# Shared expert tiles: what is loaded ahead, where the shared tiles stand, and which weight loads are skipped

## The chip, the cores and the metric

The kernel runs on one core of one Trainium2 chip. The metric is the device time of one execution in microseconds, lower is better. Before the change three runs gave 1647.45, 1639.26 and 1640.06 us, median 1640.06 us. PE is TensorE's matmul side and PEld its weight load, DVE is VectorE, ACT is ScalarE, POOL is GpSimd, SP is SyncE, which issues most transfers here.

## The reference, cut to what matters

The program is two graph layers and two expert layers in a row on 1250 nodes of 512 features, each with a layer norm and a residual. The change touches only the first expert layer, the two best of eight experts for each node:

```
def _L0_ffn_ref(x, gate_w, w1, w3, w2):
    xf = x.reshape(-1, D)
    gate_logits = xf @ gate_w.T
    weights, indices = jax.lax.top_k(gate_logits, TOP_K)        # TOP_K = 2 of 8
    weights = jax.nn.softmax(weights, axis=-1)
    combine = zeros((N, E)).at[arange(N)[:, None], indices].add(weights)
    for e in range(E):
        h = jax.nn.silu(xf @ w1[e].T) * (xf @ w3[e].T)          # 512 -> 1536, twice
        y = h @ w2[e].T                                         # 1536 -> 512
        out = out + combine[:, e:e + 1] * y

x = x + _L0_gnn_ref(_layernorm(x), edge_index_t)
x = x + _L0_ffn_ref(_layernorm(x)[None], ...)[0]
x = x + _L1_gnn_ref(_layernorm(x), edge_attr_4, edge_attr_8, edge_index, ...)
x = x + _L1_ffn_ref(_layernorm(x)[None], ...)[0]
```

The inputs are drawn with a fixed seed. With them the eight experts get 297, 332, 313, 288, 320, 312, 311 and 327 of the 2500 pairs of node and expert.

## The kernel before, in words

The pairs are sorted by expert into halves of 64 rows (`HALF`). Two halves of one expert make a tile of 128 rows. A half that is left over in an expert shares a tile with a half of another expert. There are 19 tiles with one expert (`ALONE`, numbers 0 to 18) and 4 shared ones (`SHARED`, numbers 19 to 22). `ORDER` puts the shared ones ahead of the tiles that `AHEAD` names, so that their second set of weights has time to come. The weights of one expert are three up chunks (`up[b]`, 128x4096 floats, 2048 KB each) and three down chunks (`down[b]`, 128x2048 floats, 1024 KB each).

A tile with one expert goes through three steps of two engines: ACT copies a piece of weights into a rounded high part (line 1214), DVE makes the low part (line 890), and PE multiplies high by high, high by low and low by high (line 1574). A shared tile needs no split: `shared_up` (line 1596) multiplies 64 rows by one expert's weights and 64 rows by the other's, in chunks 0, 1 and 2, and `shared_down` (line 1612) does the same for the down chunks. Between them `turn_hidden` transposes (line 1565). The order on PE is: up 0, up 1, turn 0, up 2, turn 1, turn the next rows, down 0, turn 2, down 1, down 2.

A shared tile's first set of weights lies where that of every tile lies (the main buffers). Its second set lies in four places that happen to be free: an area of 4096 floats (`xs_at`) for up 0 and then up 2 and down 2, the area of the split weights (`shared_up1`) for up 1, which is free only when the tile before has been multiplied, the area of the split hidden rows (`shared_down1`), and 2048 floats of spare room (`shared_down0`) for down 0.

SP issues all these loads on its one queue in the order of the code (lines 2039 to 2073). While a tile with one expert runs, the main loads of the next tile are issued, each when its chunk has been split. A main load is skipped as a whole if the flag `te_new` is 0, because the next tile has the same expert. After that loop come the loads ahead for a shared tile: up 0 and down 0 of its second set. When the shared tile itself runs, up 1 and down 1 follow as soon as the tile before is done, then up 2 when up 0 has been used, and so on.

The flags and the expert of each tile are worked out on DVE from the counts of the router, in a row of small operations each of which waits for the one before (lines 855 to 876). Then DVE works out slots for the edges of the later graph layer, up to line 582, and only then begins the first tile (line 895).

POOL scatters 320 columns of edge records for the later layer (line 1868) in between: 13 in a tile with one expert, 20 in a shared one. After each tile it adds the tile's result to the node sums in memory (line 1881), twice for a shared tile, and the second waits until the first has landed. After the last tile all node sums are read back (line 2080).

## Time and profile before

| what | value |
|---|---|
| median of three runs | 1640.06 us |
| the profiled execution | 1645.26 us |
| its span, first to last instruction | 1643.3 us |
| PE busy | 1410.8 us, 86% of the span |
| DVE, ACT, POOL busy | 1212.7, 1021.4, 975.2 us |
| mean granted TensorE clock | 0.939 of full speed |
| the expert layer on PE | from 130.15 us to about 837.7 us |

The page gives busy time by engine, the chain of work that ended last, and the costliest groups of instructions. In a row of instructions stand start, duration, engine, line and operation, and in square brackets the idle time of the engine before it with what ended it. A row of a stretch gives the busy time and the count of each engine, the granted clock, the mean busy share of the 16 DMA engines and GB/s. The change touches 4 of the 23 tiles and the loads around them, so the stretches of those four and of the loads before them are what is read.

### The profile page before, as it was taken

How to read it: one execution, taken by the hardware profiler on the slowest of the kernel's cores; microseconds unless marked ns; L12 is line 12 of the kernel's file. 1: busy time of each engine (PE TensorE's matmuls, PEld its weight loads, DVE VectorE, ACT ScalarE, POOL GpSimd, SP SyncE). 2: the span in 40 equal slices, each digit the busy share in tenths (PEclk: the TensorE clock that was granted, in tenths of full speed). 3: DMA queues.
4: the chain of work that ended last, by engine and by line, in shares of the span. 5: the costliest groups of instructions: out<-in, count | busy, mean ns of one | idle time of the engine just before them, and what ended most of it. 6: DMA issues, size and time to landing. Idle time of an engine off the chain costs nothing.

```text
span 1643.3 us, 26197 instructions
## 1 busy us (share of the span) xinstructions
PE 1410.8 (86%) x8774; PEld 846.3 (51%) x8774; DVE 1212.7 (74%) x1636; ACT 1021.4 (62%) x2442; POOL 975.2 (59%) x850
## 2 busy tenths in 40 slices
PE   5848997999799996997977888879887888888998
PEld 3636772788458862885454333333332333335787
DVE  7888980899359961995384888879887888885655
ACT  6356871788258851884345777767776777773443
POOL 4155885588857885688544566667665766662000
PEclk9869998999899997999989999999999999998999
DMA  9255779955977599829945677767776777764421
GB/s 321 114 223 174 253 264 359 360 182 196 378 259 254 167 383 376 311 31 379 343 143 193 212 230 233 233 229 238 231 233 223 232 230 228 230 220 159 137 103 51
DMA packets 96460, 382.70 MB, mean 233 GB/s; under 512 B 24250, under 2 KB 26484, under 8 KB 81355
## 3 DMA queue, kind: packets, MB, share of 16 engines
q1 hardware_dynamic: 50680, 268.63, 42.7%
q0 software_dynamic: 45648, 112.41, 25.0%
q8 instruction: 71, 1.16, 0.3%
q14 instruction: 61, 0.50, 0.1%
HBM read 378.96 MB, written 77.16 MB: 278 GB/s over the span
## 4 chain that ended last, share of the span: by engine, by line
PE 64%; DVE 12%; DMA 6%; ACT 6%; another core or an unknown queue 5%; issue 5%; SPq 1%; POOL 0%; DVEq 0%; ACTq 0%; POOLq 0%
PE pair L1574 28%; PE pair L1724 5%; PE pair L1707 5%; DMA shared_up<-in_w 4%; PE pair L1607 4%; ACT arena L1372 4%; PE pair L1721 4%; DVE arena L1021 3%; PE pair L1810 3%; PE pair L1821 3%; PE pair L1622 3%; PE pair L1674 2%; PE pair L1565 2%; PE pair L1667 2%
## 5 line engine op out<-in xcount | busy, mean ns | idle before, releaser
L1868 POOL DMA_INDIRECT sorted_edges<-arena x320 | 466.9, 1459 | 106.8 <-issue 96.9
L1918 POOL DMA_INDIRECT arena<-node_table,arena x352 | 336.7, 957 | 232.5 <-DVE arena L1021 131.1
L890 DVE TENSOR_TENSOR weights_hl<-arena,weights_hl 128x1024 fp32r<-128x1024 f32 x342 | 405.4, 1223 | 63.2 <-ACT weights_hl L1214 59.5
L1214 ACT ACTIVATE weights_hl<-arena 128x1024 fp32r<-128x1024 f32 x342 | 352.0, 1059 | 46.8 <-PE pair L1574 45.4
L1372 ACT ACTIVATE arena<-arena 128x32 f32<-128x32 bf16 x1408 | 359.3, 343 | 2.1 <-DVE arena L1000 2.1
L1574 PE MATMUL pair<-weights_hl,rows_hl 128*128 128x512 f32 x1368 | 327.4, 397 | 4.5 <-DVE rows_hl L895 1.8
L1021 DVE TENSOR_TENSOR arena<-pair,arena 128x768 f32<-128x768 f32 x352 | 319.2, 949 | 0.0
L1574 PEld LDWEIGHTS pair<-weights_hl,rows_hl 128*128 128x128 f32 x1368 | 253.2, 189 | 70.1 <-DVE weights_hl L890 9.7
L1707 PE MATMUL pair<-arena 64*128 64x512 f32 x704 | 193.1, 628 | 27.8 <-issue 18.7
L1033 DVE SCALAR_TENSOR_TENSOR arena<-arena,pair 128x1024 f32<-128x1024 f32 x88 | 112.6, 1279 | 86.2 <-remote 75.1
L1574 PE MATMUL pair<-weights_hl,hidden_hl 128*128 128x512 f32 x684 | 165.6, 395 | 0.0
L909 DVE TENSOR_TENSOR arena<-pair,arena 128x512 f32<-128x512 f32 x69 | 47.3, 685 | 151.1 <-PE pair L1607 97.3
L1724 PE MATMUL pair<-arena 128*32 128x256 f32 x2112 | 150.8, 423 | 0.0
L1574 PEld LDWEIGHTS pair<-weights_hl,hidden_hl 128*128 128x128 f32 x684 | 124.9, 188 | 25.4
L1607 PE MATMUL pair<-arena 128*64 128x512 f32 x320 | 94.2, 627 | 50.5 <-DMA shared_up<-in_w 50.5
L1252 ACT ACTIVATE arena<-pair 128x512 f32<-128x512 f32 x69 | 41.3, 599 | 151.4 <-PE pair L1607 136.8
L1724 PEld LDWEIGHTS pair<-arena 128*32 128x32 f32 x2112 | 80.1, 121 | 94.8 <-issue 72.4
L1721 PE MATMUL pair<-arena 128*32 128x512 f32 x704 | 103.2, 659 | 20.3 <-DVE arena L1033 17.3
L1707 PEld LDWEIGHTS pair<-arena 64*128 64x128 f32 x704 | 61.1, 188 | 109.6 <-issue 105.4
L1014 DVE TENSOR_TENSOR arena<-pair,arena 128x512 f32<-128x512 f32 (+1 forms) x176 | 97.1, 552 | 26.8 <-DMA arena<-node_table,arena 9.7
L1881 POOL DMA_INDIRECT node_sums<-arena x27 | 48.4, 1793 | 97.2 <-ACT arena L1260 62.7
L1674 PE MATMUL pair<-arena 64*64 64x256 f32 x704 | 61.0, 414 | 49.2 <-ACT arena L1308 32.9
(288 smaller groups left out, 1535.9 us busy)
## 6 DMA issues: line engine op xcount, KB each, us to landing
arena<-in_w SPq DMA_DIRECT2D x77, 2048.0 KB
arena<-in_w SPq DMA_DIRECT2D x77, 1024.0 KB
sums<-arena SPq DMA_DIRECT2D x88, 512.0 KB
shared_up<-in_w SPq DMA_DIRECT2D x4, 2048.0 KB, 16.9
arena<-in_v SPq DMA_DIRECT2D x16, 512.0 KB, 4.2
pair_rows<-arena SPq DMA_DIRECT2D x1, 5934.0 KB
arena<-pair_rows SPq DMA_DIRECT2D x23, 256.0 KB
arena<-node_table,arena POOLq DMA_INDIRECT x352
```

The lines of the kernel that those rows point to most:

```text
L890: v.tensor_tensor(out=part[s][:, 1], in0=by_chunk(n)[4], in1=part[s][:, 0].bitcast(F32), op=ALU.subtract).then_inc(v_low, 1)
L1021: v.tensor_tensor(out=m[:, t, 2:8].rearrange("p (w m) u -> p w m u", w=2), in0=w34.unsqueeze(2).to_broadcast([128, 2, 3, MUL]), in1=rows_i ...
L1033: v.scalar_tensor_tensor(out=run_sum[s % NSUM], in0=run_sum[(s - 1) % NSUM], scalar=g_same[:, s:s + 1], in1=sum_pair[:, :], op0=ALU.mult, ...
L1214: a.activation(out=part[s][:, 0], in_=cols, func=ACT.Copy).then_inc(a_high, 1)
L1372: done = a.activation(out=picks[s % NPICK][:, j, c], in_=hot[s // HOT_STEPS % NHOT][:, :, s % HOT_STEPS, j], func=ACT.Copy, scale=recs[:, ...
L1574: mm = pe.matmul(out=bank[:, :], lhsT=st[:, a], rhs=part[s][:, w, half * 512:(half + 1) * 512], start=begins and (a, w) == (0, 0), stop=en ...
L1607: mm = pe.matmul(out=banks[2 + 2 * s + c][HALF * h:HALF * (h + 1), :], lhsT=xS[:, at:at + HALF], rhs=w[:, k, c], start=k == 0, stop=k == 3 ...
L1707: pe.matmul(out=tp_bank[(i + h) % Q], lhsT=act3[batch % 2][p, k * 128:(k + 1) * 128], rhs=m4_sb[p], start=True, stop=True).then_inc(p_tp, 1)
L1721: mm = pe.matmul(out=bank, lhsT=pick, rhs=m[:, 1:5], start=True, stop=True, skip_group_check=True)
L1724: mm = pe.matmul(out=bank.rearrange("p (b u) -> p b u", b=4)[:, c - 1:4:4 - c], lhsT=pick, rhs=m[:, 0:c + 5:c + 4], start=c == 1, stop=Tru ...
L1868: g.indirect_dma_start(out=sorted_edges, out_offset=bass.IndirectOffsetOnAxis(ap=slot_i[:, j:j + 1], axis=0), in_=er[:, j, :], in_offset=N ...
L1918: g.indirect_dma_start(out=row, out_offset=None, in_=table, in_offset=bass.IndirectOffsetOnAxis(ap=senders[:, i:i + 1], axis=0)).then_inc( ...
```

## The change

Four things change. First, of the second set the first half of up 1 is now loaded ahead in place of down 0. It goes to the spare room, and down 2 follows into the same room when up 1 has been used. The other half of up 1 (`other_up1b`), down 0 and down 1 are loaded when the tile before is done. `shared_up` waits for the two halves of up 1 apart. Second, the shared tiles stand ahead of tiles 4, 8, 13 and 17, before ahead of 4, 9, 14 and 18. Third, the left-over halves are placed in ascending order of experts, and right behind the tiles with one expert that are in use, before in descending order from the end. The main buffers hold the second half's expert, before the first half's. Fourth, the main loads of a shared tile, and of the tile behind it, are skipped if that expert is in place already. Before they were always issued. For this DVE does more small operations.

```diff
-AHEAD = (4, 9, 14, ALONE - 1)
+AHEAD = (4, 8, 13, 17)
...
-        shared_down0, xS, hS = spare(2048), spare(512), [spare(512) for _ in range(2)]
-        up_odd = [w.rearrange("p (k c h) -> p k c h", k=4, c=2) for w in (carve(4096, xs_at), shared_up1)]
-        down_odd = [w.rearrange("p (k d) -> p k d", k=4) for w in (shared_down0, shared_down1, carve(2048, xs_at))]
+        other_spare, xS, hS = spare(2048), spare(512), [spare(512) for _ in range(2)]
+        other_up = [carve(4096, xs_at).rearrange("p (k c h) -> p k c h", k=4, c=2)] + [
+            w.rearrange("p (k c h) -> p k c h", k=2, c=2) for w in (other_spare, other_up1b)]
+        other_down = [w.rearrange("p (k d) -> p k d", k=4) for w in (other_down0, other_down1, other_spare)]
...
+            T.did(v.tensor_scalar(out=over, in0=end_t[:, E0 - 1:E0], scalar1=float(ALONE), scalar2=float(TILE),
+                                  op0=ALU.max, op1=ALU.mult))
+            T.wait()
...
-            for again in [slice(ALONE, NTE, 2)] + [slice(i, i + 1) for i in AHEAD]:
-                T.wait()
-                T.did(v.memset(ap=te_new[:, again], constant=1))
+            for n, i in enumerate(AHEAD):
+                at = ALONE + 2 * n + 1
+                T.wait()
+                T.did(v.tensor_tensor(out=te_new[:, at:at + 1], in0=te[:, at:at + 1], in1=te[:, i - 1:i],
+                                      op=ALU.not_equal))
+                T.wait()
+                T.did(v.tensor_tensor(out=te_new[:, i:i + 1], in0=te[:, i:i + 1], in1=te[:, at:at + 1],
+                                      op=ALU.not_equal))
...
                 if c < 2 and follows_shared(i):
-                    a.wait_ge(*used(ORDER[o - 1], 1))
+                    a.wait_ge(*used(ORDER[o - 1], (1, HB)[c]))
...
-                pe.wait_ge(d_up_odd[s], 16 * (p + 1 if s else 2 * p + b // 2 + 1))
+                pe.wait_ge(d_up_other[s], 16 * (p + 1 if s else 2 * p + b // 2 + 1))
...
                 for k in range(4):
+                    if s and k == 2:
+                        pe.wait_ge(d_up_other[2], 16 * (p + 1))
...
-                        odd = odd_row(p)
-                        load_up_odd(odd, 0)
-                        load_down_odd(odd, 0)
+                        other = other_row(p)
+                        load_other_up(other, 0, 0)
+                        load_other_up(other, 1, 1)
                 elif i >= ALONE:
                     row, new = of_tile(ORDER[o + 1])
-                    odd = odd_row(i)
+                    other = other_row(i)
                     s.wait_ge(*used(ORDER[o - 1], NCH - 1))
-                    load_up_odd(odd, 1)
-                    load_down_odd(odd, 1)
+                    load_other_up(other, 1, 2)
+                    for b in range(2):
+                        load_other_down(other, b)
                     s.wait_ge(*used(i, 0))
-                    load_up_odd(odd, 2)
+                    load_other_up(other, 2, 0)
                     load_up(row, new, 0)
                     s.wait_ge(*used(i, 1))
+                    load_other_down(other, 2)
                     load_up(row, new, 1)
                     s.wait_ge(*used(i, 2))
-                    load_down_odd(odd, 2)
                     load_up(row, new, 2)
```

SP's queue in a shared tile, before. `weights_used` counts the chunks that PE has used, `in_w13` holds the up weights, `in_w2` the down weights; 128x4096 is 2048 KB, 128x2048 is 1024 KB:

```order
L2001 ISA [waits weights_used]
L2001 DMA shared_up1<-in_w13 128x4096
L2005 ISA
L2005 DMA shared_down1<-in_w2 128x2048
L2001 ISA [waits weights_used]
L2001 DMA arena<-in_w13 128x4096
L2009 ISA
L2009 DMA arena<-in_w13 128x4096
L2009 ISA [waits weights_used]
L2009 DMA arena<-in_w13 128x4096
L2005 ISA [waits weights_used]
L2005 DMA arena<-in_w2 128x2048
```

The same place now:

```order
L2026 ISA [waits weights_used]
L2026 DMA other_up1b<-in_w13 128x2048
L2030 ISA
L2030 DMA other_down0<-in_w2 128x2048
L2030 ISA
L2030 DMA other_down1<-in_w2 128x2048
L2026 ISA [waits weights_used]
L2026 DMA arena<-in_w13 128x4096
L2034 ISA
L2034 DMA arena<-in_w13 128x4096
L2030 ISA [waits weights_used]
L2030 DMA arena<-in_w2 128x2048
```

Ahead of the second set's up 2 (the first 128x4096 into arena) stand 3072 KB in both, before as up 1 and down 1, now as half of up 1, down 0 and down 1. Down 2 has moved up, ahead of the next tile's up 1.

PE at up 1 of a shared tile, before. The `up_in` counters are of the main loads, `up_odd_in` and now `up_other_in` of the second set:

```order
L1607 MATMUL pair<-arena 64x512 [waits up_in1,up_odd_in1,hidden_made,rows_high]
L1607 MATMUL pair<-shared_up,arena 64x512
L1607 MATMUL pair<-arena 64x512
L1607 MATMUL pair<-shared_up,arena 64x512
L1607 MATMUL pair<-arena 64x512
```

And now:

```order
L1630 MATMUL pair<-arena 64x512 [waits up_in1,up_other_in1,hidden_made,rows_high]
L1630 MATMUL pair<-arena 64x512 x7
L1630 MATMUL pair<-other_up1b,arena 64x512 [waits up_other_in2]
L1630 MATMUL pair<-arena 64x512
L1630 MATMUL pair<-other_up1b,arena 64x512
```

Of up 1's 16 products 8 now stand ahead of the wait for the load that is issued late.

DVE at the experts and flags of the tiles, before:

```order
L860 TENSOR_TENSOR arena<-arena 128x64 [waits v_turn]
L863 TENSOR_REDUCE arena<-arena 128x8 [waits v_turn]
L865 TENSOR_TENSOR arena<-arena 128x8 [waits v_turn]
L867 TENSOR_SCALAR arena<-arena 128x27 [waits v_turn]
L869 MEMSET arena 128x1 [waits v_turn]
L871 TENSOR_TENSOR arena<-arena 128x26 [waits v_turn]
L874 MEMSET arena 128x4 [waits v_turn]
L874 MEMSET arena 128x1 [waits v_turn] x4
```

And now, where the pair of 889 and 892 stands four times in all:

```order
L866 TENSOR_SCALAR arena<-arena 128x1 [waits v_turn]
L869 TENSOR_SCALAR arena<-arena 128x8 [waits v_turn]
L871 TENSOR_TENSOR arena<-arena 128x64 [waits v_turn]
L874 TENSOR_REDUCE arena<-arena 128x8 [waits v_turn]
L876 SCALAR_TENSOR_TENSOR arena<-arena 128x8 [waits v_turn]
L879 TENSOR_TENSOR arena<-arena 128x8 [waits v_turn]
L881 TENSOR_SCALAR arena<-arena 128x27 [waits v_turn]
L883 MEMSET arena 128x1 [waits v_turn]
L885 TENSOR_TENSOR arena<-arena 128x26 [waits v_turn]
L889 TENSOR_TENSOR arena<-arena 128x1 [waits v_turn]
L892 TENSOR_TENSOR arena<-arena 128x1 [waits v_turn]
```

Five memsets are gone, eight comparisons of one column and three other small operations have come here, and one more stands further up, at `over`.

## Rows read from the trace of the kernel before

**Rows 1.** Waits, in total, times and longest, us: engine, line, waited for.

```profile
PE pair L1607 <- DMA shared_up<-in_w: 50.5, 4, 16.8
```

**Rows 2.** Timeline of PE: up 0, up 1, up 2 of shared tiles.

```profile
243.63 7.09 PE L1607 MATMUL pair<-arena 128*64 128x512 f32 x32
262.77 1.09 PE L1607 MATMUL pair<-arena 128*64 128x512 f32 x1 [12.05 <-DMA shared_up<-in_w]
272.80 7.09 PE L1607 MATMUL pair<-arena 128*64 128x512 f32 x32
...
424.90 7.09 PE L1607 MATMUL pair<-arena 128*64 128x512 f32 x32
...
453.15 7.09 PE L1607 MATMUL pair<-arena 128*64 128x512 f32 x32
...
605.31 7.09 PE L1607 MATMUL pair<-arena 128*64 128x512 f32 x32
...
638.64 7.09 PE L1607 MATMUL pair<-arena 128*64 128x512 f32 x32
...
764.28 7.09 PE L1607 MATMUL pair<-arena 128*64 128x512 f32 x32
...
792.07 7.09 PE L1607 MATMUL pair<-arena 128*64 128x512 f32 x32
```

**Rows 3.** Stretches: busy us by engine, granted clock, DMA share, GB/s.

```profile
217.00:243.60 26.60, 26.60 (x125) 21.40 (x123) 23.57 (x23) 20.41 (x24) 22.33 (x15) 1.00 1.00 366
243.63:277.70 34.07, 22.02 (x93) 7.43 (x94) 1.38 (x2) 2.47 (x4) 26.40 (x22) 0.80 1.02 377
711.10:737.70 26.60, 26.60 (x126) 21.65 (x125) 25.34 (x26) 22.63 (x26) 22.34 (x15) 1.00 0.18 24
```

**Rows 4.** Chain of work that ended last: start, us, what.

```profile
245.18 17.46 DMA shared_up<-in_w
262.77 9.52 PE pair L1607 x32
...
426.43 15.99 DMA shared_up<-in_w
...
606.84 22.25 DMA shared_up<-in_w
```

**Rows 5.** Timeline of SP's queue, the load issued behind up 1.

```profile
245.70 0.33 SPq L2005 DMA_DIRECT2D shared_down<-in_w  x1
```

**Rows 6.** DMA issues of 243.6 to 292 us: KB, us to landing.

```profile
shared_down<-in_w SPq DMA_DIRECT2D x1, 1024.0 KB, 19.5
```

**Rows 7.** DMA issues of the page, the small late loads.

```profile
arena<-in_v SPq DMA_DIRECT2D x16, 512.0 KB, 4.2
```

**Rows 8.** Stretches around a short stall of PE, columns as in rows 3.

```profile
162.00:165.30 3.30, 1.61 (x6) 0.67 (x5) 1.51 (x4) 2.81 (x4) 1.21 (x1) 1.00 0.00 1
165.30:168.70 3.40, 3.27 (x8) 2.59 (x9) 2.35 (x4) 1.77 (x2) 2.79 (x3) 0.50 0.76 130
```

**Rows 9.** Timeline of DVE: experts and flags of tiles, and its first tile work.

```profile
95.51 0.17 DVE L865 TENSOR_TENSOR arena<-arena 128x8 f32<-128x8 f32 x1
95.72 0.38 DVE L867 TENSOR_SCALAR arena<-arena 128x27 f32<-128x27 f32 x1
...
96.52 0.56 DVE L874 MEMSET arena<- 128x4 int32 x5
...
129.41 0.69 DVE L895 TENSOR_TENSOR rows_hl<-pair,rows_hl 128x512 fp32r<-128x512 f32 x1
```

**Rows 10.** Timeline of POOL: the adds to the node sums.

```profile
696.68 1.63 POOL L1881 DMA_INDIRECT node_sums<-arena  x1 [0.30 <-issue]
...
723.27 1.63 POOL L1881 DMA_INDIRECT node_sums<-arena  x1 [0.30 <-issue]
...
812.91 1.63 POOL L1881 DMA_INDIRECT node_sums<-arena  x1 [8.10 <-ACT arena L1260]
820.15 2.34 POOL L1881 DMA_INDIRECT node_sums<-arena  x1 [5.61 <-DMA node_sums<-arena]
```

More of the change, by code:

```diff
@@ L92 @@
               bound_here=2 * NT, not_own=NT, next_tile=E0 * NT,
[L93 removed]
+              next_kind=2 * E0, kind_unit=2 * E0, tile_of=NTE, half_of=2 * SHARED)
 NFIRST = NPAD + NT + 2 * TOP + 1
@@ L351, in program @@
         d_up, d_dn = ([sem(f"{n}_in{b}") for b in range(HB)] for n in ("up", "down"))
-        d_up_odd, d_dn_odd = [sem(f"up_odd_in{i}") for i in range(2)], [sem(f"down_odd_in{i}") for i in range(HB)]
+        d_up_other, d_dn_other = ([sem(f"{n}_other_in{i}") for i in range(HB)] for n in ("up", "down"))
         d_in = [sem(f"rows_in{i}") for i in range(2)]
@@ L829, in vector @@
             T.wait()
-            T.did(v.scalar_tensor_tensor(out=shift_t, in0=base_t[:, E0:], scalar=float(HALF * (HALVES - 1)), in1=limit_t,
-                                         op0=ALU.add, op1=ALU.subtract))
+            T.did(v.tensor_scalar(out=over, in0=end_t[:, E0 - 1:E0], scalar1=float(ALONE), scalar2=float(TILE),
+                                  op0=ALU.max, op1=ALU.mult))
+            T.wait()
+            T.did(v.scalar_tensor_tensor(out=shift_t, in0=base_t[:, E0:], scalar=over, in1=limit_t, op0=ALU.add,
+                                         op1=ALU.subtract))
             T.wait()
@@ L1617, in shared_down @@
                 pe.wait_ge(d_dn[b], 16 * (o + 1))
-                pe.wait_ge(d_dn_odd[b], 16 * (p + 1))
+                pe.wait_ge(d_dn_other[b], 16 * (p + 1))
                 for k in range(4):
-                    for h, w in enumerate((down[b], down_odd[b])):
+                    for h, w in enumerate((other_down[b], down[b])):
                         at = k * 128 + HALF * h
```

55 lines of the change are left out of this document (33 added, 22 removed).

## The prediction

> **What bounds the kernel now.** I read the waits first, in total and by engine. One of them belongs to the shared tiles alone: PE stands still four times, 50.5 us in sum, until the load into shared_up has landed [rows 1]. The timeline of PE puts it into the tile. In the first shared tile up 0 starts at 243.63 us, up 1 should follow at 250.7 and starts at 262.77 behind 12.05 us of idle time, and up 2 starts at 272.80 [rows 2]. So up 2 starts 29.2 us after the tile. In the other three it is 453.15 - 424.90 = 28.25, 638.64 - 605.31 = 33.3 and 792.07 - 764.28 = 27.8 us. Up 0 and up 1 with a transpose would take 7.1 + 7.1 + 0.7 = 14.9 us. The stalls and the slow clock behind them thus cost 13 to 18 us a tile, 59 us in sum, and this is all there is to win: from up 2 on, a shared tile has no wait of note.
>
> Next, what the load waits for. The stretches show the 16 DMA engines full, share 1.00 at 366 GB/s while the tile before runs and 1.02 at 377 GB/s from the shared tile's start until 277.7 us [rows 3]. The load is issued at 245.18 and lands 17.46 us later; down 1 is issued 0.52 us after it and lands at 245.70 + 19.5 = 265.2, 2.6 us after up 1 at 262.64 [rows 4 to 6]. At 377 GB/s the 1.05 MB of a down chunk take 2.8 us. So the load isn't slow, it stands in a full queue and is served in the order of issue. That decides the case: in a loaded shared tile a change of order alone moves little, what helps is fewer bytes.
>
> **Which loads go.** With the counts of the reference (297, 332, 313, 288, 320, 312, 311, 327) there are 18 full tiles, of experts 0 0 1 1 1 2 2 3 3 4 4 5 5 6 6 7 7 7, and one half each of experts 0, 2, 3, 4, 5, 6. Unused places are given expert 7. Before, the shared tiles hold 7|7, 6|5, 4|3, 2|0, now 0|2, 3|4, 5|6, 7|7, and the main buffers have 2, 4, 6, 7 (the second half). Loaded before: tiles 0, 2, the first shared, 4, 5, 7, the second, 9, 11, 13, the third, 14, 15, the fourth, 18, which is 15 sets. Now 0, 2, first, 4, 5, 7, second, 8, 9, 11, third, 15, which is 12. Skipped are the main load of the fourth shared tile (7 is in place), and those of the tiles behind the third and the fourth. Only the first of these three stands ahead of a stall. The others come when PE isn't waiting for loads: a tile of one expert keeps PE busy for all of its 26.6 us with the queue full as well as nearly empty (24 GB/s) [rows 3], so they are worth nothing.
>
> **The three loaded shared tiles.** What has gone into the queue by the time up 2 of the second set is through is the same before and after: up 0 and 1 MB ahead, nine main chunks in 9.4 MB, then 3 MB, then up 2 with 2 MB. Up 2 lands three units of 1 MB behind the old up 1, and at 2.6 to 2.8 us each that is 8.1 us. The second half of up 1 now lands one unit earlier than up 1 did, at 16 us after the start instead of 19, and its 3.5 us of products are done by 22. Then PE waits again, for up 2. That wait is new. In the first tile it ends at 262.64 + 8.1 + 0.1 = 270.8, 27.2 us after the start, against 29.2: 2.0 us won. The second shared tile now stands behind a tile that was loaded and so has the surroundings of the old third: 606.84 + 22.25 + 8.2 = 637.3, 32.0 us, against 33.3: 1.3 us. The third has those of the old second: 426.43 + 15.99 + 8.2 = 450.6, 25.7 us, against 28.25: 2.5 us. Sum 5.8 us. Down 0 and down 1 land ahead of up 2, so they aren't late. Down 2 has one unit and the next tile's up 0 ahead of it, is there some 9 us after up 2 and is wanted 15 us after it. It pushes the next tile's up 1 back by a unit, which is wanted only in that tile's second third. Bounds of the 5.8: the unit at 2.6 gives 7, and 3.1 gives 4.
>
> **The fourth shared tile.** No main load is under way, the tile before had an empty queue. SP issues up 1's half 1.55 us after the start (245.18 - 243.63 [rows 2, 4]). A lone load of 512 KB takes 4.2 us [rows 7], of which 1.4 are its bytes, so 2.8 us go before the first byte is in use. Then come five units (1 + 1 + 1 + 2) of 2.7 us: 1.55 + 2.8 + 13.5 = 17.9 us. Half of up 1 is in at 7.1 us, ahead of its use at 10.6. Up 2 starts at 18 instead of 27.8: 9.8 us won. Between 8 (if the start is 2 us later) and 12.9 (no wait at all). The Trainium skill, "DMA: Bandwidth & Descriptors", section "Anatomy of one DMA", gives each transfer about 2.0 us fixed plus its bytes at 436 GB/s. If it were paid anew by each transfer in a full queue, down 1 would have landed 4.4 us behind up 1, and the row has 2.6, so here it is hidden; for the lone load it would make the 17.9 us about 16 to 17, some 1.5 us more won.
>
> **The clock.** Behind the old stall the 32 passes of up 1 take 9.52 us instead of 7.09, 2.4 us [rows 4]. In the new order the first slow piece is followed by another wait, which hides it, but the wait for up 2 is 4 to 5 us of idle time in a tile that has just been idle. Near 162 us PE was idle for 1.7 of 3.3 us, and behind that came 3.4 us at a granted clock of 0.50, which is 1.2 instead of 2.4 GHz [rows 8], and costs 1.7. I take 1.7 us for up 2 in each of the three tiles, and 0.9 in the fourth, where the wait is 3 us: 6.0 us lost. Between 0 and 2.4 each, so 0 to 9.6.
>
> **DVE.** Added are four small operations and eight comparisons of one column, all in the row that waits for itself; from L865 to the next row 0.21 us pass, so 12 x 0.21 = 2.5 us. Five memsets of 0.56 us go [rows 9]. Net 1.9 us. This row of operations runs without a gap into slots and the first tile's L895 at 129.41, and PE's first product waits for that, so nothing covers it. Between 1.2 and 2.5.
>
> **POOL.** It must not be late at the end. In the fourth tile it is through with its 20 scatters 8.10 us before the first add at 812.91, and the second add starts 7.2 us later [rows 10]. With this tile 8.9 us shorter POOL is 0.8 us late, and 9.6 more for the two adds. Behind it stand two tiles now instead of one. In the first it has 13 scatters, 26.6 us with an add (696.68 to 723.27), as long as PE takes, so it stays 9 to 10 us late. In the last there are 6 scatters, some 13 us with an add against 26.6. It is in time with 3 us to spare: no cost, at worst 3.
>
> **Sum.** 5.8 + 9.8 - 6.0 - 1.9 = 7.7 us less. From the profiled 1645.26 this makes 1637.6, and from the median, which is 5.2 us lower, 1640.06 - 7.7 = 1632.4 us. All times from here on are by the median.
>
> **Rivals.**
> - The second idle time doesn't lower the clock. For it: PE does half of up 1 between the two waits. Against it: 1.7 us of idle time was followed by a lower clock elsewhere [rows 8]. It gives 15.6 - 1.9 = 13.7 us: 1626.4.
> - The skip doesn't reach the fourth tile, because a count or the flag is other than I worked out. Then all four are loaded: 5.8 and 1.8 more (27.8 against 26), less 4 x 1.7 and 1.9: 1641.2, no change. For it: nothing in the trace shows the new flags. Against: the stretch of 24 GB/s at 711 us lies just where the worked-out experts have tile 17 skipped [rows 3].
> - The loads in flight share the engines instead of being served in turn. Then half of up 1, down 0, down 1 and up 2 all land with the last, at 27.2, 32.0 and 25.7 us; half of up 1 (3.5 us, 1.7 for the clock) and a transpose (0.7) still follow, and up 2 starts 3.9, 4.6 and 3.4 us later than before. The fourth tile wins 27.8 - 23.9 = 3.9. With DVE's 1.9 the kernel is 9.9 us slower: 1650. It decides as soon as up 1's half lands less than 6 us ahead of up 2. Against it: 2.6 us between two loads issued 0.52 us apart. The Trainium skill, "DMA: Bandwidth & Descriptors", section "Queues, rings and completion order", has each engine take descriptors in ring order, and warns that transfers needn't complete in it; by that rule this case can't be shut out, the rows speak against it.
> - POOL is late at the end: its adds take 10 us apart instead of 7. 3 us lost at the node sums: 1635.4.
>
> **Chances.** Forecast 0.58, no lower clock 0.20, skip fails 0.08, shared service 0.06, POOL late 0.08. About 0.5% (8 us) is what can be told from no change. The forecast's own range, 3 to 12 us won, puts 0.27 of its 0.58 beyond 8 us; with the second case faster gets 0.47. Slower by over 0.5%: 0.06 and a little from unknown places, 0.07. The rest, 0.46, is no change. The range: the terms' bounds give 0 to 15 us won, and 1 us for the median: 1624 to 1641.
>
> **What would show it.** In the three loaded tiles two waits of PE in place of one: 5 to 6 us inside up 1 and 4 to 5 ahead of up 2, at 27, 32 and 26 us after the start. In the fourth no wait inside up 1 and 3 us ahead of up 2, the tile some 38 us long. Twelve main loads, and a nearly empty queue behind the fourth. The first product 1.9 us later. It is wrong if up 2 starts much ahead of these marks, if the fourth tile still takes 47 us, or if the last add waits for POOL.

## The result, and the profile after

The changed kernel takes 1650.25 us (median of 14 runs, 1643.67 to 1656.18), the kernel before in the same comparison 1639.90 us (14 runs). The ratio, the time of a kernel over that of the kernel before, is 1.0058, 95% interval 1.0040 to 1.0076. The forecast was 7.7 us less, 1632.4; the kernel became 10.35 us slower instead, outside the range of 1624 to 1641. The profiled execution took 1658.75 us with a span of 1656.4, against 1645.26 and 1643.3.

The two spans differ by 13.1 us. I split them at marks that both have: the first and the last of the 23 results of the expert tiles (ACT, the activation into yo), and the first and the last sum of the message loop (DVE, into run_sum). The numbers of this table, and all tile lengths below, are differences of such start times in the timelines.

| stretch, us | before | after | difference |
|---|---|---|---|
| start to the first tile's result | 162.5 | 173.9 | +11.4 |
| first result to the last | 675.2 | 669.8 | -5.4 |
| last result to the message loop | 66.8 | 66.5 | -0.3 |
| message loop | 594.6 | 600.3 | +5.7 |
| loop to the end | 144.2 | 145.9 | +1.7 |

So the part that the prediction was mostly about did get shorter, and the loss lies ahead of it and behind it.

**The shared tiles.** The waits of PE from 160 to 845 us (engine, line, waited for: us in total, times, longest) answer to [rows 1]:

```profile
PE pair L1630 <- DMA other_up1b<-in_w: 20.5, 3, 10.0
PE pair L1630 <- DMA arena<-in_w: 18.1, 4, 5.4
```

One kind of wait, 50.5 us in four times, has become two, of 20.5 us in three times and 18.1 in four. The timeline of PE shows them in each tile and answers to [rows 2] (start, busy us, what, idle time just before):

```profile
255.01 10.52 PE L1630 MATMUL pair<-arena 128*64 128x512 f32 x48
271.18 1.11 PE L1630 MATMUL pair<-other_up1b,arena 128*64 128x512 f32 x1 [5.65 <-DMA other_up1b<-in_w]
282.54 8.78 PE L1630 MATMUL pair<-arena 128*64 128x512 f32 x32 [4.78 <-DMA arena<-in_w]
...
409.88 10.52 PE L1630 MATMUL pair<-arena 128*64 128x512 f32 x48
430.37 1.12 PE L1630 MATMUL pair<-other_up1b,arena 128*64 128x512 f32 x1 [9.97 <-DMA other_up1b<-in_w]
441.59 9.56 PE L1630 MATMUL pair<-arena 128*64 128x512 f32 x32 [4.02 <-DMA arena<-in_w]
...
596.20 10.52 PE L1630 MATMUL pair<-arena 128*64 128x512 f32 x48
611.55 1.12 PE L1630 MATMUL pair<-other_up1b,arena 128*64 128x512 f32 x1 [4.84 <-DMA other_up1b<-in_w]
624.00 8.81 PE L1630 MATMUL pair<-arena 128*64 128x512 f32 x32 [5.38 <-DMA arena<-in_w]
...
751.33 10.52 PE L1630 MATMUL pair<-arena 128*64 128x512 f32 x48
769.82 8.78 PE L1630 MATMUL pair<-arena 128*64 128x512 f32 x32 [3.95 <-DMA arena<-in_w]
```

The first row of each group is up 0 and the half of up 1 loaded ahead, the second the other half, the third up 2. Up 2 starts 27.5, 31.7, 27.8 and 18.5 us after its tile. It runs in part at the lower clock: 8.8 us and once 9.6, where 32 products at the full clock take 7.1 [rows 2]. The granted clock is 0.81 from 282.54 to 291.30 us and from 769.82 to 778.60, and 0.74 from 441.60 to 451.10, where 1.00 is 2.4 GHz and the lower of the two levels is 1.2 GHz. In the fourth tile there is no wait inside up 1. The bytes of the hardware queue, which carries SP's loads, fell from 268.6 to 240.3 MB: 28.3 MB, three sets.

**Ahead of the expert layer.** The other view that matters is the timeline of ACT at the diagonals. These are 80 activations, four to a step; PE multiplies each step with the marks and then raises the semaphore p_start, and ACT, which has buffers for four steps, waits for it. The last row of each view is DVE's, at the first operation that needs the last product. Before:

```profile
100.20 23.27 ACT L1199 ACTIVATE arena<-arena 125x125 bf16<-125x125 f32 x80 [14.37 <-DVE arena L544]
...
126.02 0.49 DVE L567 SCALAR_TENSOR_TENSOR arena<-arena,pair 125x320 int32<-125x320 int32 x1
```

After:

```profile
102.49 9.37 ACT L1218 ACTIVATE arena<-arena 125x125 bf16<-125x125 f32 x32 [16.05 <-issue]
114.93 1.27 ACT L1218 ACTIVATE arena<-arena 125x125 bf16<-125x125 f32 x4 [3.06 <-remote]
121.28 1.27 ACT L1218 ACTIVATE arena<-arena 125x125 bf16<-125x125 f32 x4 [5.09 <-remote]
124.14 11.69 ACT L1218 ACTIVATE arena<-arena 125x125 bf16<-125x125 f32 x40 [1.58 <-PE pair L1556]
...
136.67 0.49 DVE L570 SCALAR_TENSOR_TENSOR arena<-arena,pair 125x320 int32<-125x320 int32 x1 [8.52 <-PE pair L1556]
```

ACT begins 2.3 us later, as the flags take longer, and then stops three times. "Remote" means that the row names no instruction as the releaser. What released it are the raises of p_start. The trace's events have all 20 (these are times of events, no view of the profile), and they were late:

```text
p_start raised at, us: 105.15 106.31 107.47 108.62 114.90 121.26 124.11 124.17 124.23 124.29 126.80 127.96 129.12 129.80 ... 136.65
```

Up to 108.62 each comes 1.16 us behind the last. The next two come after 6.3 and 6.4 us, and three more within 0.2 us behind 124.11. ACT resumes 0.02 to 0.03 us behind 114.90, 121.26 and 124.11. The products were shown as done long before: those of the steps raised at 114.90, 121.26 and 124.11 end at 109.3, 110.4 and 111.5, so the raises are 5.6, 10.9 and 12.6 us behind them. The start of a product is measured and its end is modelled, so it isn't shown whether the product itself or only its signal is late. This ends about when POOL's pair scatters end (the last starts at 121.37). The last rows of the two views show who pays: DVE needs the last product for the slots. Before, that product was shown as done at 124.28 us and DVE came to it at 126.02, without a wait and with only 1.7 us to spare. Now DVE waits 8.52 us, and the first expert product starts at 141.37 instead of 130.15 us.

### The profile page after: what moved, and what is told of

The parts are those of the page before. It is cut to its first block and busy times, and to the rows that moved or that the text cites. A ratio compares the mean times of both kernels' runs of the same rounds, so it can differ in the third digit from the quotient of the medians.

```text
span 1656.4 us, 26216 instructions
## 1 busy us (share of the span) xinstructions
PE 1429.0 (86%) x8774; PEld 855.5 (52%) x8774; DVE 1215.0 (73%) x1643; ACT 1021.4 (62%) x2442; POOL 977.7 (59%) x850
## 3 DMA queue, kind: packets, MB, share of 16 engines
q8 instruction: 71, 1.16, 0.3%
## 5 line engine op out<-in xcount | busy, mean ns | idle before, releaser
L1747 PE MATMUL pair<-arena 128*32 128x256 f32 x2112 | 154.8, 432 | 0.0
L1033 DVE TENSOR_TENSOR arena<-pair,arena 128x512 f32<-128x512 f32 (+1 forms) x176 | 97.1, 552 | 27.5 <-DMA arena<-node_table,arena 9.5
L1630 PE MATMUL pair<-arena 128*64 128x512 f32 x352 | 100.5, 667 | 18.1 <-DMA arena<-in_w 18.1
L1904 POOL DMA_INDIRECT node_sums<-arena x27 | 53.8, 1991 | 89.9 <-ACT arena L1279 63.7
```

The source lines that it names most:

```text
L1630: mm = pe.matmul(out=banks[2 + 2 * s + c][HALF * h:HALF * (h + 1), :], lhsT=xS[:, at:at + HALF], rhs=w[:, c], start=k == 0, stop=k == 3, s ...
L1747: mm = pe.matmul(out=bank.rearrange("p (b u) -> p b u", b=4)[:, c - 1:4:4 - c], lhsT=pick, rhs=m[:, 0:c + 5:c + 4], start=c == 1, stop=Tru ...
```

## The experiments

The experiments ran on four chips, and each ratio is against runs of the kernel before on the same chip. The medians of before were 1643.7 us on the first (before_again, after_again, before_nine_ops, after_up2_first) and 1670.7, 1672.0 and 1669.3 on the other three, so whole times are compared as ratios only. The difference stands in the message loop: it takes 591.4 to 600.6 us in the two profiles of the result and the four of the first chip, and 616.2 to 627.1 us in the eleven others, whatever the kernel. On one chip it differs by 7 to 10 us between the profiles, so a small difference of two ratios says little. The stretches ahead of the loop agree across chips (the six kernels with the changed kernel's weight loads have 669.5 to 670.9 us of "expert") and are compared directly. "Diagonals" is from ACT's first activation there to the start of its last, "expert" from the first result to the last.

| kernel | ratio (95%) | diagonals | first result | expert |
|---|---|---|---|---|
| before_again | one run | 22.9 | 161.7 | 674.4 |
| after_again | one run | 32.9 | 171.6 | 670.9 |
| before_nine_ops | 1.0068 (1.0037, 1.0099) | 31.7 | 171.6 | 675.1 |
| nine_ahead_of_pairs | 1.0009 (0.9984, 1.0034) | 23.2 | 164.4 | 675.6 |
| pool_waits_starts | 1.0031 (0.9998, 1.0063) | 29.7 | 169.8 | 670.1 |
| pool_after_diagonals | one run | 22.9 | 191.4 | 669.9 |
| scans_after_diagonals | one run | 31.9 | 198.4 | 669.5 |
| after_all_loaded | 1.0094 (1.0059, 1.0129) | 35.5 | 172.4 | 679.4 |
| after_ring20 | 1.0030 (1.0000, 1.0060) | 29.3 | 170.6 | 670.3 |
| after_up2_first | 0.9904 (0.9872, 0.9937) | 32.9 | 171.3 | 643.6 |
| up2_first_flags_late | 0.9892 (0.9858, 0.9927) | 36.7 | 171.9 | 645.9 |
| up2_first_one_ahead | 0.9825 (0.9783, 0.9866) | 26.8 | 166.6 | 643.0 |
| up2_first_two_ahead | 0.9849 (0.9803, 0.9895) | 30.6 | 169.1 | 646.0 |
| up2_first_ring20 | 0.9898 (0.9852, 0.9943) | 29.0 | 167.3 | 644.1 |
| up2_first_loads_late | 1.0000 (0.9970, 1.0030) | 34.3 | 189.3 | 645.7 |

### Is the stall chance, and does the later start bring it on?

Both kernels once more, unchanged, and before with nine idle operations ahead of its memsets:

```diff
+            for _ in range(9):
+                T.wait()
+                T.did(v.tensor_tensor(out=te_new[:, 1:2], in0=te[:, 1:2], in1=te[:, 0:1], op=ALU.not_equal))
```

> The kernel before, unchanged, for a second profile. The profile of the changed kernel is 13.1 us longer in span: the first tile begins 11.2 us later (ACT stands still twice, 3.1 and 5.1 us, while it makes the diagonals of the edge slots), the expert layer is 5 us shorter, and the message loop of the later graph layer is 5.7 us longer. Theory A (chance): the stalls of ACT and the length of the message loop vary from execution to execution, so a second profile of the old kernel may show a stall too, and a loop that differs from 594.6 us by some us. Theory B (the change): this profile has no stall of ACT at the diagonals (23.3 us for them) and a loop within 1.5 us of 594.6.

> The changed kernel once more. Theory A (chance): the stalls of ACT at the diagonals go or have another length, and the message loop is nearer to 595 than to 600 us. Theory B (the change): the diagonals take again some 33 us instead of 23, and the loop again some 600 us. By both the expert layer from the first to the last result of a tile takes 670 us, 5 less than before.

> The kernel before with nine small comparisons of one column more on DVE where the changed kernel has its flags (they write a value that is there already). If only their own time counts, it is 9 x 0.2 = 1.8 us slower. If the later start of the diagonals against the first weight loads and the scatters of pairs brings on the stall of ACT, it is 5 to 12 us slower, and the diagonals take over 30 us in its profile.

The second profiles have no stall in before and the same stall in after (the activations stop at the same place, after 32). And before_nine_ops, which has nothing else of the change, got it too:

```profile
101.43 9.37 ACT L1202 ACTIVATE arena<-arena 125x125 bf16<-125x125 f32 x32 [16.01 <-issue]
111.65 1.27 ACT L1202 ACTIVATE arena<-arena 125x125 bf16<-125x125 f32 x4 [0.85 <-PE pair L1540]
115.89 1.27 ACT L1202 ACTIVATE arena<-arena 125x125 bf16<-125x125 f32 x4 [2.97 <-remote]
120.17 1.27 ACT L1202 ACTIVATE arena<-arena 125x125 bf16<-125x125 f32 x4 [3.01 <-remote]
123.03 10.53 ACT L1202 ACTIVATE arena<-arena 125x125 bf16<-125x125 f32 x36 [1.59 <-PE pair L1540]
```

1.8 us of added work cost 11 us by the ratio (the medians differ by 15.0). So the buffers, the order of the loads and the skips are not what causes it.

### Is it the later start as such, or the distance to the scatters?

The same nine operations, now ahead of the pair numbers, so that POOL's scatters come later by as much as DVE's scans and ACT's diagonals:

```diff
+            for _ in range(9):
+                T.wait()
+                T.did(v.tensor_tensor(out=te_new[:, 1:2], in0=base_t[:, 0:1], in1=end_t[:, 0:1], op=ALU.not_equal))
             for kk, pick in enumerate((pick1, pick2)):
```

> The kernel before with nine one-column comparisons of DVE (0.2 us each, 1.8 us in all), put not ahead of the flags but ahead of the pair numbers, so that POOL's 20 pair scatters and DVE's row starts both come 1.8 us later and keep their distance. Theory A (what decides is how the scatters of POOL and the scans of DVE lie to each other, since both then move in step): no stall, the 80 activations of the diagonals take 23.3 us as in before, first expert product 1.8 us later, 1641 to 1646 by the median of before. Theory B (any later start of the diagonals brings on the stall, as by the clock or by a transfer that runs at a fixed time): stall of 8 to 10 us, diagonals 32 to 33 us long, 1650 to 1660.

```profile
101.49 22.11 ACT L1202 ACTIVATE arena<-arena 125x125 bf16<-125x125 f32 x76 [16.12 <-DVE arena L544]
123.83 1.27 ACT L1202 ACTIVATE arena<-arena 125x125 bf16<-125x125 f32 x4 [0.23 <-PE pair L1540]
```

The diagonals start at 101.49 us, 0.06 behind those of before_nine_ops, and there is no stall but 0.23 us. A later start by itself does nothing; what has changed is the distance to the scatters. It isn't the other chip either: after_all_loaded ran on the same one and has the stall. The other experiment on it lets the scatters of the changed kernel wait for the row starts:

```diff
             g.wait_ge(d_zero, 16)
+            g.wait_ge(v_starts, 1)
```

> The changed kernel, but POOL's pair scatters wait for the row starts (102.5 us) and so begin with DVE's scans instead of 6.6 us ahead of them. Theory A (how scatters and scans lie to each other decides): the stall changes or goes; if it goes, the diagonals take 23.3 us, the scatters end at 102.5 + 20 x 1.42 = 131 us, the rows come some 3 us later, and the first product starts at about 137 instead of 141.4 us: 1645 to 1648. Theory C (PE's completions are held as long as the scatters run, however they lie): the diagonals last until the scatters end, 29 us and more, with stalls, first product at 141 or later: 1650 to 1656.

It lies between the theories: the first 60 activations run through to 119 us, then come five short stops, and the diagonals take 29.7 us. Here the scatters begin at 102.64 us, 0.8 behind the first scan.

### What does it take: scatters, scans, full DMA engines?

```diff
 pool_after_diagonals, ahead of the pair scatters:
+            g.wait_ge(p_start, NG)
 scans_after_diagonals, between the row starts and the scans of the counts:
+            v.wait_ge(p_start, NG)
 up2_first_loads_late, ahead of SP's first weight loads:
+            s.wait_ge(p_start, NG)
```

> The changed kernel, but POOL's pair scatters wait until the last product of the diagonals. Theory A: with no scatter beside them PE's completions come at once, the diagonals take 23.3 us from 102.5 us on. Rival D (DVE's scans alone, or the transfers alone, hold PE up): stall stays, 30 us or more. The time itself is longer, since the rows come 25 us later: first product at some 155 us, 1665 to 1672.

> The changed kernel, but DVE's scans of the counts wait until the last product of the diagonals, so that POOL's scatters have only PE and ACT beside them. Theory A (it takes scans and scatters together): diagonals 23.3 us without a gap, POOL's scatters 1.28 us apart throughout. Rival E (scatters alone hold PE's completions): stall of 8 us with scatters 1.28 us apart. The time is longer by the scans, 26 us from 126 us on: first product at 159, 1665 to 1672.

> The kernel after_up2_first, but SP issues the first two weight loads (2 x 2.1 MB) only when the last product of the diagonals is through, so that the scatters have the queues for themselves. Theory H (it takes full DMA engines to hold PE's completions): no stall, diagonals done at 125, first product at about 131 to 134: ratio 0.985 to 0.987. Theory F (scatters alone do it): stall as before, diagonals done at 135, the loads issued then land at 136 + 12 us, later than the first product wants them: 8 us or so lost against after_up2_first, ratio 0.993 to 0.996.

ACT in pool_after_diagonals, in scans_after_diagonals and in up2_first_loads_late:

```profile
101.17 23.26 ACT L1218 ACTIVATE arena<-arena 125x125 bf16<-125x125 f32 x80 [15.72 <-DVE arena L547]
```

```profile
103.15 10.53 ACT L1219 ACTIVATE arena<-arena 125x125 bf16<-125x125 f32 x36 [16.09 <-issue]
116.37 1.27 ACT L1219 ACTIVATE arena<-arena 125x125 bf16<-125x125 f32 x4 [2.68 <-remote]
122.74 1.27 ACT L1219 ACTIVATE arena<-arena 125x125 bf16<-125x125 f32 x4 [5.10 <-remote]
```

```profile
118.66 1.27 ACT L1218 ACTIVATE arena<-arena 125x125 bf16<-125x125 f32 x4 [5.82 <-remote]
123.63 12.84 ACT L1218 ACTIVATE arena<-arena 125x125 bf16<-125x125 f32 x44 [3.71 <-remote]
```

With the scatters behind the diagonals the stall is gone, though the scans and the weight loads were still there. Without the scans it stays, and without the weight loads too. So the stall needs the scatters beside PE's steps, and the theory that it takes scans and scatters together has fallen. The scatters alone aren't enough for it: in before they run beside the same steps without one. The scans still have a part: they set the pace of the scatters. Alone these follow each 1.28 us. In before they go to 1.42 us with the first scan, at 100.25 us; in the changed kernel only from 108.70 on, and the first late raise of p_start is the one due just then. The other kernels don't bear out that the two belong together: in pool_waits_starts the slow pace sets in at about 106 us and the raises keep their step until 113.19, and in scans_after_diagonals the pace stays at 1.28 us and the raises are late all the same. The start of a scatter and that of the first scan lie 0.05 us apart, the scan ahead, in before, before_again and nine_ahead_of_pairs; in after, before_nine_ops, after_up2_first and after_all_loaded the scan is 0.17 to 0.28 us behind. The 1.42 us are the step of DVE's own loop, a scan and a masked copy (102.49 to 103.91 in the changed kernel's timeline).

The Trainium skill, "SBUF — State Buffer", section "Who interferes with whom", lets an instruction of VectorE with two inputs in SBUF contend with a GpSimd instruction that reads it; the change from 1.28 to 1.42 us agrees. The Trainium skill, "SBUF — State Buffer", section "SBUF: two separate sides", has it that PE and ACT "never wait on anyone" there. That sentence is on ports, and it says nothing of when the signal of finished work comes. Here signals came 5.6 to 12.6 us behind the shown ends of PE's products; whether a port has a part in it, no run shows.

### Does 0.2 us of distance decide?

One operation of the flags, over_half, moved from behind the pair numbers to ahead of them, in the kernel with up 2 first (below), and in a second kernel half_end with it. DVE's work and the start of its scans stay; only the scatters begin later. From the first scatter to the first scan it is 6.6 us in after_up2_first, 6.4 with one operation ahead and 5.9 with two.

```diff
+            T.did(v.tensor_scalar(out=over_half, in0=over, ...))
             for kk, pick in enumerate((pick1, pick2)):
...
-            T.did(v.tensor_scalar(out=over_half, in0=over, ...))
```

> The kernel after_up2_first with one operation of the flags (over_half, 0.19 us) moved ahead of the pair numbers. DVE does the same work and its scans start at the same time; only POOL's scatters begin 0.19 us later. In the kernels with the stall the first scan began 0.17 to 0.28 us behind the start of one of POOL's scatters (which follow each 1.28 us), in the three without it 0.05 us ahead of one. Here it would be 0.02 us ahead. Theory A (how the scans lie to the scatters decides): no stall, diagonals 23.3 us, first product at 131 instead of 140: ratio to before 0.985 (after_up2_first had 0.990). Rival (the stall has another cause, such as the start of the diagonals counted from the beginning): stall as before, ratio 0.990.

> The same with two operations (over_half and half_end, 0.46 us) moved ahead of the pair numbers. The scans would begin 0.29 us ahead of a scatter. Theory A with a narrow window: the stall is there, in whole or in part, ratio 0.990; with a wide one it is gone as for one operation, 0.985. Rival (the distance doesn't matter): the same as after_up2_first and as the one with one operation, 0.990.

```profile
101.55 16.32 ACT L1218 ACTIVATE arena<-arena 125x125 bf16<-125x125 f32 x56 [16.03 <-DVE arena L547]
118.94 1.27 ACT L1218 ACTIVATE arena<-arena 125x125 bf16<-125x125 f32 x4 [1.07 <-PE pair L1556]
122.53 1.27 ACT L1218 ACTIVATE arena<-arena 125x125 bf16<-125x125 f32 x4 [2.33 <-PE pair L1556]
124.00 4.74 ACT L1218 ACTIVATE arena<-arena 125x125 bf16<-125x125 f32 x16 [0.20 <-remote]
```

These are ACT's rows with one operation ahead. The scan stands 0.05 us ahead of a scatter, the scatters take the slow pace from there on, and the diagonals take 26.8 us instead of 32.9. The stall is smaller, but not gone as I had expected, though the slow pace is there from the start: this distance is not all there is. With two ahead they take 30.6 us. The first result comes 4.6 us earlier than in after_up2_first with one, 2.1 with two. The kernel with one ahead has the lowest ratio of all that ran, 0.9825 of before, but its interval overlaps with that of the kernel with two.

### Is PE held, or only its signals?

20 buffers for the diagonals instead of 4, so that ACT needs no p_start:

```diff
-                for i in range(4)]
+                for i in range(20)]
...
-                if k >= 4:
-                    a.wait_ge(p_start, k - 3)
+                if k >= 20:
+                    a.wait_ge(p_start, k - 19)
...
-                    done = a.activation(out=diag[k % 4][:, c], in_=ident[:EP, :EP], func=ACT.Identity,
+                    done = a.activation(out=diag[k % 20][:, c], in_=ident[:EP, :EP], func=ACT.Identity,
```

> The kernel after_up2_first with 20 buffers for the diagonals in place of 4, so that ACT never waits for PE's completions there. Theory F (only the signals of PE's finished products are held back while POOL scatters, PE itself runs on): ACT's 80 activations take 23.3 us without a gap, PE follows each, and DVE's wait for the last product ends at about 126 us; first product at about 131 instead of 140 us, 8 to 9 us saved, ratio to before 0.985 (after_up2_first had 0.990). Theory G (PE itself stands still): ACT runs through, PE's 20 steps still end at 135, nothing saved, 0.990.

> The changed kernel with the same 20 buffers, to see the change without what it sets off in the diagonals. Theory F: start of the expert layer 8.5 us earlier than in the changed kernel, which leaves 1.9 to 2.3 us for the flags against 5.4 us won in the shared tiles: ratio to before between 0.998 and 1.002 (the changed kernel had 1.0058). Theory G: 1.0058 as before.

ACT in up2_first_ring20:

```profile
101.40 12.27 ACT L1218 ACTIVATE arena<-arena 125x125 bf16<-125x125 f32 x42 [16.07 <-issue]
113.91 0.69 ACT L1218 ACTIVATE arena<-arena 125x125 bf16<-125x125 f32 x2 [0.24 <-issue]
115.33 0.40 ACT L1218 ACTIVATE arena<-arena 125x125 bf16<-125x125 f32 x1 [0.74 <-issue]
...
122.42 8.37 ACT L1218 ACTIVATE arena<-arena 125x125 bf16<-125x125 f32 x28 [1.00 <-issue]
```

Neither theory is right. ACT has no semaphore to wait for here and still slows down at 113.9 us, to single activations 0.7 or 1.4 us apart, and runs freely again from 122.42 on. Its own signals to PE come late too: up to 110.78 us they keep their step of 1.16 us, the next then stand in the events at 113.91, 116.77, 120.30 and 123.15, where 111.94 and 113.1 were due for the first two and ACT's row of the third is shown as ended at 114.60: 2.0, 3.7 and 5.7 us late. The profile models the ends of matmuls, not those of ACT. So ACT's completions are held beside the scatters as PE's are. DVE's are not: its scans and masked copies, each of which waits for the signal of the one before, keep their step of 1.42 us in the changed kernel from 102.49 to 126.55 us. About 4 us of the 10 are saved (diagonals 29.0 and 29.3), not 8, and the ratio of up2_first_ring20, 0.9898, is not told from the 0.9904 of after_up2_first.

### Do the diagonals gain from an earlier start?

The whole block that makes the tiles' experts and flags (20 operations of DVE from 95.02 to 99.65 us in the changed kernel; the expectation says 18), moved behind the row starts:

> The kernel after_up2_first (1630.7 us), with the whole block of DVE that makes the tiles' experts and the flags (18 operations, 4.6 us) moved behind the row starts, ahead of the scans of the counts. ACT's diagonals and PE's products for them so start 4.6 us earlier, the first weight loads 2.8 us later, the scans at the same time. Theory A (position of scans to scatters decides): scans unchanged, so the stall stays but fewer steps lie in it; diagonals end 1 to 4 us earlier: 1626 to 1630. Theory B (a start of the diagonals later than about 100 us brings the stall): no stall, diagonals done at 97 + 23.3 = 121, first product at about 130 instead of 140: 1618 to 1622. Rival: the weights come too late now and the first product waits for them: 1628 or more.

The diagonals start at 98.31 instead of 101.47 us and end no earlier (36.7 us, last start 135.0 against 134.4): all of the start that was won went into the stall. The weight loads, issued at 106.23, were not late.

### What the parts of the change are worth

The changed kernel with before's five memsets in the place of the eight comparisons, so that nothing more is skipped:

> The changed kernel without the skips: the flags are set by five memsets as in before (0.56 us) in place of the eight comparisons (1.56 us), so all four shared tiles and the tiles behind them load. By the steps of the prediction: the fourth shared tile goes from 39 back to 46 us or more (skip worth 8 to 10 us there), the flags are 1.0 us shorter, so 6 to 9 us slower than the changed kernel where the stall in the diagonals stays: 1656 to 1660. Rival: the skip is worth nothing because POOL or the loads behind take it back: equal to the changed kernel within 3 us. The start of the diagonals lies between those of before and after; if a later start as such matters the stall of 8 us is there in part or whole, if it goes the time is 1648 to 1652.

The fourth shared tile takes 49.7 us instead of 39.4, and the expert layer 679.4 instead of 669.8: the skip is worth 9.6 us. Without it the new order of the loads and the moved places make the expert layer 4.2 us longer than before's 675.2. The ratio, 1.0094, is 15.7 us (the medians differ by 14.9), close to the sum of the start (+9.9 by the first result of before) and these 4.2. The flags were 1 us shorter, and the stall, 35.5 us of diagonals, was longer.

Then SP's order. In the changed kernel SP issues the other set's down 0 and down 1 ahead of up 2. Here up 2 goes first:

```diff
                     load_other_up(other, 1, 2)
+                    s.wait_ge(*used(i, 0))
+                    load_other_up(other, 2, 0)
                     for b in range(2):
                         load_other_down(other, b)
-                    s.wait_ge(*used(i, 0))
-                    load_other_up(other, 2, 0)
```

> The changed kernel with one other order of loads: up 2 of the second set is issued ahead of down 0 and down 1. By the queue that serves in the order of issue up 2 lands 2 units of 1 MB earlier, 5.4 us, in each of the three loaded shared tiles, and down 0 and down 1 are still in time. The tiles then take 43, 48 and 43 us instead of 48.5, 53.4 and 48.8, the fourth 36 instead of 39, so it is some 18 us faster than the changed kernel, about 1632. If the loads shared the engines instead, the order would change next to nothing, and the time would stay at 1650.

```profile
252.53 10.52 PE L1630 MATMUL pair<-arena 128*64 128x512 f32 x48
268.56 1.12 PE L1630 MATMUL pair<-other_up1b,arena 128*64 128x512 f32 x1 [5.51 <-DMA other_up1b<-in_w]
275.33 7.09 PE L1630 MATMUL pair<-arena 128*64 128x512 f32 x32
```

This is the first shared tile. Up 2 is 22.8 us after the tile, not 27.5, PE doesn't wait for it, and it runs at the full clock: 7.09 us. The four tiles take 42.0, 45.2, 40.9 and 35.5 us against 48.5, 53.4, 48.8 and 39.4, in sum 26.5 less, where some 18 were expected. PE waits for up 2 in the fourth tile alone, 1.72 us, and there too the 32 products behind the wait take 7.09 us. That the place in SP's queue sets when up 2 lands is shown by this.

up2_first_loads_late (above) shows the price of loads that come late: with the first two issued behind the diagonals the first result comes at 189.3 us instead of 171.3, and the ratio is 1.0000, where 0.993 to 0.996 were expected.

## Why the prediction was wrong

**What bounds the shared tiles, and the fourth one: right.** The loads are served in the order of issue, 12 sets are loaded, the fourth tile is the only one that the skip helps. Up 2 was said to start at 27.2, 32.0, 25.7 and 18 us after the tile and started at 27.5, 31.7, 27.8 and 18.5. Only the third is off, by 2.1 us, and no run shows why. The wait inside up 1 was said to be 5 to 6 us and was 5.65, 9.97 and 4.84. The fourth tile was said to be 38 us long and took 39.4. The Trainium skill, "DMA: Bandwidth & Descriptors", section "Anatomy of one DMA", gives its 2.0 us for transfers that GpSimd issues, and the loads here are issued by SP. The 16 to 17 us that the prediction works out from it, beside its sum, are not borne out: the fourth tile's up 2 started at 18.5.

**The size of the shared tiles: too high by 4.2 us.** With the clock the prediction gives the four tiles 0.3, -0.4, 0.8 and 8.9 us, in sum 9.6. Against the old tiles with the same surroundings (48.4, 52.6, 47.5 and 47.0 us) they won -0.1, -0.8, -1.3 and 7.6, in sum 5.4. Of the missing 4.2, 2.1 are the third tile's late up 2. Most of the rest is the clock: 9.56 - 7.09 = 2.5 us in the second tile instead of 1.7, and 1.7 in the fourth instead of 0.9, behind a wait of 3.95 us. The rival without a lower clock is ruled out by the same rows.

**DVE: the size of the flags was right, and the step that failed is the one from there to the first product.** "This row of operations runs without a gap into slots" stands in the prediction, and so only the row's own time went into the sum. The flags were to cost 1.9 us and cost 2.3 (the first scan at 102.49 against 100.20; 2.0 in the second pair of profiles). I followed that row down to the first product and took the diagonals beside it as a piece of fixed length, with nothing in the sum for them, though DVE waits for their last product and had 1.7 us to spare. The row has a gap now, 8.52 us, and the piece isn't of fixed length: the shift takes DVE and ACT away from POOL's scatters, whose start hung on the pair numbers, and the diagonals take 32.9 us instead of 22.9. The first product came 11.2 us later where 1.9 stood in the sum. That before_nine_ops has the same stall, that nine_ahead_of_pairs has not, and that it goes with the scatters moved away, shows the cause: the shift against the scatters. What in them holds the signals is open. The trace of before had no such wait at this place, though it had 81.5 us of ACT and 75.1 of DVE "remote" in the message loop, which I had not asked about.

**POOL's tail: right.** From the last tile's result to the message loop it took 66.8 us before and 66.5 after.

**The message loop: not in the sum, +5.7 us in the profiles, and open.** It took 594.6 and 592.3 us in the two profiles of before, 600.3 and 598.7 in those of after. But before_nine_ops has 600.6 and after_up2_first 591.4 on the chip of before_again and after_again, so it isn't a matter of the change's loads. The loop has the same kind of wait (engine, line, waited for: us in total, times, longest; before, then after):

```profile
ACT arena L1308 <- remote: 81.5, 22, 6.0
DVE arena L1033 <- remote: 75.1, 40, 6.0
```

```profile
ACT arena L1327 <- remote: 93.1, 24, 5.8
DVE arena L1052 <- remote: 77.3, 38, 5.8
```

ACT's row doesn't carry the difference: it is 89.9 us in before_again and 69.5 in after_again. DVE's row, the wait ahead of the loop's sums, goes with the length of the loop: 72.3 to 78.4 us in the six profiles with a loop of 591 to 601 us, 99.7 to 119.2 in the eleven with 616 and more. POOL gathers beside PE there. That completions held back by gathers make up the difference is argued from these rows and was not tried.

**The account of the 10.35 us.** By the profile: 11.4 at the start (2.3 flags, some 9 stall), 5.4 won in the expert layer, 7.1 behind it, in sum 13.1; the medians have about 3 less of it. Without the stall and the part behind the expert layer 5.4 - 2.3 = 3.1 us would have been won by the profiles, where the forecast said 7.7: 4.6 of the 18 us between forecast and result are mis-sized terms, the rest wasn't in the sum. The nearest to that which ran, after_ring20 with 4 us less stall, has 1.0030 (1.0000 to 1.0060). The rival on the slower side, shared service, gave 1650 and so the right number for a wrong reason: up 2 isn't late as it says.

## What to carry to other kernels

One or two microseconds of small work on one engine can cost many times as much if it shifts a tight handshake against the DMA issues of another engine: beside the length of an edit, ask what moves against what, and put such work ahead of the point from which both depart. A wait that the profile puts down to "remote" deserves a look at when the semaphore was raised before one counts on the products' shown ends. And in a full queue, put the load that is wanted first ahead: in the changed kernel two loads that PE wants only 10 us after the start of up 2 (292.28 against 282.54 us in the first tile) stood ahead of it, and that cost 26 us in four tiles.

## What the runs showed of the hardware

- While POOL issues indirect scatters, the raises for PE's finished products came 5.6 to 12.6 us behind the shown, modelled ends (114.90 for 109.3, 124.11 for 111.5), up to 6.4 us apart where 1.16 was the step, and then in a burst (124.11, 124.17, 124.23, 124.29 us). ACT's came up to 5.7 us late in up2_first_ring20 (120.30 for 114.60). DVE's scans and copies kept their step of 1.42 us beside the same scatters. Where the scatters were moved away, ACT's 80 activations took 23.26 us without a gap; where DVE's scans or the weight loads were moved away, the lateness stayed. Why the scatters do this, and why in before they don't, is open. The diagonals took 22.9 to 36.7 us in these kernels, with the same work of ACT, PE and POOL in each.
- POOL's scatters follow each 1.28 us alone and each 1.42 us in step with DVE's scan and masked copy.
- A wait of PE of 3.95 us was followed by 32 products in 8.78 us at a granted clock of 0.81, a longer one (9.97 us, and then 4.02) by 9.56 at 0.74. A wait of 1.72 us (after_up2_first, fourth tile) was followed by 7.09, as without a wait.
